# Moving the place of TensorE's loop jump, and of two DVE statistics steps, in a fused attention and quantised feed-forward kernel

**Profile.** How to read it: one execution, slowest core, us unless ns; L and a number is a source line. 1 busy time by engine, 2 the same in 40 slices (tenths; PEclk the granted TensorE clock), 3 DMA queues, 4 the chain that set the end, 5 groups by cost and what they waited for, 6 DMA issues and landing times.

```text
span 2237.6 us, 46878 instructions
## 1 busy us (share of the span) xinstructions
PE 2159.8 (97%) x16712; PEld 1048.1 (47%) x16712; DVE 1640.4 (73%) x3108; ACT 655.2 (29%) x1009; POOL 1216.9 (54%) x877
## 2 busy tenths in 40 slices
PE   3999999999999989999999999999999999999999
PEld 1444444444445444444444444444444444444444
DVE  6776767677767555777877877877877778778774
ACT  2233324333333322222222222222222322222221
POOL 2266667575656444555555555555555555555553
PEclk9999999999999999999999999999999999999999
DMA  9647566564756445333333333343343333333333
GB/s 254 182 117 183 140 155 150 135 175 119 184 120 182 108 137 185 71 86 87 81 86 83 80 90 82 79 92 82 76 95 78 80 92 76 86 86 78 89 70 71
DMA packets 449418, 251.82 MB, mean 113 GB/s; under 512 B 367282, under 2 KB 373938, under 8 KB 449300
## 3 DMA queue, kind: packets, MB, share of 16 engines
q1 hardware_dynamic: 448404, 246.99, 45.4%
q0 software_dynamic: 320, 0.97, 0.3%
q10 hardware_dynamic: 576, 2.10, 0.2%
HBM read 99.01 MB, written 59.77 MB: 71 GB/s over the span
## 4 chain that ended last, share of the span: by engine, by line
PE 94%; DVE 2%; issue 2%; DMA 1%; ACT 0%; POOL 0%; SPq 0%; DVEq 0%; ACTq 0%; POOLq 0%
PE acc L977 23%; PE prj L977 7%; PE prj L1346 7%; PE ops L1346 7%; PE acc L1327 5%; PE acc L1328 5%; PE acc L1331 5%; PE ops L1348 3%; PE prj L1348 3%; PE sps L1021 2%; PE sps L1332 2%; PE acc L1332 2%; PE sps L1330 2%; PE acc L1330 2%; PE acc L1329 2%; PE sps L1329 2%
## 5 line engine op out<-in xcount | busy, mean ns | idle before, releaser
L977 PE MATMUL acc<-late 128*128 128x512 f16 x2304 | 526.1, 387 | 35.3 <-issue 22.9
L977 PEld LDWEIGHTS acc<-late 128*128 128x128 f16 x2304 | 223.3, 99 | 307.3 <-issue 54.9
L208 POOL TENSOR_TENSOR qk<-qk,xh 128x1408 f32<-128x1408 f32 x64 | 165.6, 2588 | 230.1 <-DVE qk L245 230.1
L1221 DVE SCALAR_TENSOR_TENSOR qk<-acc,row_gains,xh 128x512 f32<-128x512 f32 x64 | 48.1, 751 | 260.2 <-ACT xh L1286 260.2
L203 POOL TENSOR_TENSOR qk<-qk,xh 128x1024 f32<-128x1024 f32 (+1 forms) x128 | 177.4, 1386 | 111.3 <-DVE xh L224 111.3
L213 POOL TENSOR_TENSOR v<-qk,v 128x1408 f16<-128x1408 f32 x64 | 183.0, 2859 | 100.3 <-ACT v L255 100.3
L1346 PE MATMUL prj<-late,qk 128*128 128x512 f16 x704 | 214.8, 379 | 0.7 <-DMA qk<-v 0.7
L1346 PE MATMUL ops<-late,qk 128*128 128x512 f16 x704 | 214.7, 379 | 0.0
L255 ACT ACTIVATE v<-qk 128x1408 f16<-128x1408 f32 x64 | 88.1, 1377 | 367.4 <-POOL qk L208 367.4
L1327 PE MATMUL acc<-late,turned 128*128 128x512 f16 x512 | 194.3, 379 | 0.4 <-DVE qk L1221 0.4
L1328 PE MATMUL acc<-late,turned 128*128 128x512 f16 x512 | 194.3, 379 | 0.0
(11 more groups left out here) (158 smaller groups left out, 4431.4 us busy)
## 6 DMA issues: line engine op xcount, KB each, us to landing
normed<-late SPq DMA_DIRECT2D x64, 256.0 KB, 2.7
res<-in_L_attn_x SPq DMA_DIRECT2D x64, 256.0 KB, 3.7
attended<-res SPq DMA_DIRECT2D x64, 256.0 KB, 2.6
raw<-normed SPq DMA_DIRECT2D x64, 256.0 KB, 2.7
v<-attended SPq DMA_DIRECT2D x64, 256.0 KB, 2.7
out<-v SPq DMA_DIRECT2D x64, 256.0 KB, 2.0
late<-in_L_attn_x SPq DMA_DIRECT2D x62, 256.0 KB, 3.9
ready<-turned SPq DMA_DIRECT2D x36, 256.0 KB, 2.7
```

Source lines behind the costliest of these rows:

```text
L208: pool.tensor_tensor(blocks(v), blocks(v), spread(s[3]), ALU.mult).then_inc(q["valued"], 1)
L977: last = pe.matmul(out, lhsT, rhs, start=(at == 0), stop=(at == n - 1))
```

**Starting point.**

- time, median of 3 runs: 2242.74 us (2240.18 to 2243.91)
- the profiled execution's own time: 2239.38 us
- its span: 2237.6 us
- PE busy: 2159.8 us (97%)
- DVE busy: 1640.4 us (73%)
- POOL busy: 1216.9 us (54%)
- ACT busy: 655.2 us (29%)
- chain that ended last: PE 94%, DVE 2%, issue 2%, DMA 1%

**Task.**

```python
def _L0_attn_ref(x, w_qkv, w_out, b_out):      # x: 8 x 1024 x 512, f32, layer-normed; 8 heads of 64
    qkv = x @ w_qkv
    idx = starts[:, None] + arange(4)[None, :]  # windows of 4 tokens, a new one every 2
    q, k, v = split(qkv[:, idx], 3, axis=-1)
    attn = softmax(einsum('bnqhd,bnkhd->bnhqk', q, k) * scale, axis=-1)
    y = einsum('bnhqk,bnkhd->bnqhd', attn, v).reshape(B, N, 4, C) @ w_out + b_out
    return zeros.at[:, idx.reshape(-1), :].add(y)

def _L0_ffn_ref(x, w_gate, w_up, w_down):       # fp4_linear quantises both operands in blocks of 16
    h = silu(fp4_linear(x, w_gate)) * fp4_linear(x, w_up)     # hidden size 1408
    return fp4_linear(h, w_down)

xn = _layernorm(x)
return x + _L0_attn_ref(xn, ...) + _L0_ffn_ref(xn, ...)
```

**Change tried.** On PE the steps "q3+ q4+ q5+ a4 q6+ q7+" go from the start of the loop's second list to the end of its first list (and of the head); the tail loses its leading "q3 q4 q5 q6 q7 a4'" correspondingly. The sequence of steps that PE executes stays the same; what differs is between which two steps the loop jumps: between a3 and q3+ before, between q7+ and v0+ after. On DVE, in the head alone, "t6 W0 t7 W1 n4 V0 V1" becomes "W0 W1 V0 V1 t6 t7 n4".

```diff
--- before.py
+++ after.py
@@ -852,7 +852,7 @@
             dve.wait_ge(m_step, 9)
 
         batches(dve,
-                "Z0 t0 t1 t2 t3 t4 t5 n0 n1 n2 n3 Q0 Q1 Q2 Q3 t6 W0 t7 W1 n4 V0 V1 V2 V3 V4 V5 M0 n5 M1 n6 t0+ n7 t1+ "
+                "Z0 t0 t1 t2 t3 t4 t5 n0 n1 n2 n3 Q0 Q1 Q2 Q3 W0 W1 V0 V1 t6 t7 n4 V2 V3 V4 V5 M0 n5 M1 n6 t0+ n7 t1+ "
                 "t2+ t3+ U0 t4+ Z1 M2 n0+ U1 M3 M4 U2 M5 m0 n1+ c0 k0 M6 u0 M7 z0 g0 M8 G0 g1 n2+ n3+ w0 w1 m1 t5+ c1 "
                 "w2 k1 t6+ u1 z1 t7+ H0 w3 m2 n4+ c2",
                 "u0 z0 R4' f4' t0+ t1+ t2+ t3+ f5' d7' R5' g1 w0 f6' n0+ n1+ n2+ w1 n3+ t4+ t5+ m1 c1 k1 w2 u1 z1 f7' "
@@ -1070,12 +1070,11 @@
 
         batches(pe,
                 "M0 q0 q1 q2 q3 q4 q5 q6 q7 v0 v1 v2 M1 s0 v3 q8 q9 q10 q11 q12 q13 q14 q15 v4 v5 s1 a0 M2 v6 v7 a1 "
-                "s2 a2 q0+ q1+ q2+ W0 a3",
-                "p6' v4 s1 a0 v5 a1 p7' v6 s2 v7 a2 q0+ q1+ q2+ a3",
-                "q3+ q4+ q5+ a4 q6+ q7+ v0+ p0 a5 v1+ s0+ p1 a6 v2+ p2 a7 v3+ q8+ q9+ q10+ q11+ p3 q12+ q13+ p4 a8 "
-                "q14+ p5 q15+",
-                "q3 q4 q5 q6 q7 a4' v0 v1 p0' s0 p1' a5' v2 v3 q8 a6' p2' a7' q9 p3' a8' q10 q11 q12 p4' q13 q14 q15 "
-                "v4 a0 v5 a1 s1 p5' v6 v7 s2 a2 p6' a3 a4 p7' a5 p0 p1 a6 p2 a7 p3 a8 p4 p5 p6 p7 F0 F1 F2",
+                "s2 a2 q0+ q1+ q2+ W0 a3 q3+ q4+ q5+ a4 q6+ q7+",
+                "p6' v4 s1 a0 v5 a1 p7' v6 s2 v7 a2 q0+ q1+ q2+ a3 q3+ q4+ q5+ a4 q6+ q7+",
+                "v0+ p0 a5 v1+ s0+ p1 a6 v2+ p2 a7 v3+ q8+ q9+ q10+ q11+ p3 q12+ q13+ p4 a8 q14+ p5 q15+",
+                "v0 v1 p0' s0 p1' a5' v2 v3 q8 a6' p2' a7' q9 p3' a8' q10 q11 q12 p4' q13 q14 q15 v4 a0 v5 a1 s1 p5' "
+                "v6 v7 s2 a2 p6' a3 a4 p7' a5 p0 p1 a6 p2 a7 p3 a8 p4 p5 p6 p7 F0 F1 F2",
                 {"q": project_qk, "v": project_v, "s": scores, "a": attend, "p": project_out, "M": column_tops, "W": out_ready,
                  "F": first_products})
```

**Forecast.** PE was taken to bound the attention loop. From 2242.7 us, 24 us (28 for five jumps less 4 for waits and what is left of the jump) and 1 us at the start gave 2217.7, so 2218 us; range 2209 to 2232.

**Outcome.** Change in run time: -1.4%.

The kernel after takes 2212.57 us (median of 4 runs, 2211.84 to 2213.88) against 2242.31 us for the kernel before in the same comparison (2240.18 to 2243.91). The ratio is 0.9863, 95% interval 0.9848 to 0.9877: 29.7 us or 1.4% faster. A second comparison on another occasion gave 0.9873 (0.9855 to 0.9892).

A forecast was written before the change was run, and what follows sets the result against it.

The forecast's parts named there:

- The main cause: Attention loop on PE: five jumps back between a3 and q3+ cause gaps, 20.7 us in all, then a low clock.
- That the gaps were the jump's and not something of that spot: Attention loop on PE: five gaps between a3 and q3+, without a visible releaser, were taken for the five jumps back.
- That long work hides the jump: Attention loop on PE: 24 matmuls, some 5 us, before the jump would bring back most of 28 us.
- The strongest way to the other side: PE's queue fills, the jump comes late; gap and low clock stay, plus 1 us wait a pass: 2248 us; slower 0.03.
- The example of the feed-forward loop: Feed-forward loop on PE: jumps behind 33 matmuls with 0.4 us idle for another reason, so long work hides a jump.
- the price of a jump: Attention loop on PE: about 4.1 us gap plus 1.5 us low clock, 5.6 us per jump, 28 us for five.
- The return of 4 us as new waits: Attention loop: 4 us taken off for waits on turned weights or prj's evacuation and for what is left of the jump.
- That the waits would be for turned attention weights: Attention loop: some gain returns as waits for turned weights or prj's evacuation, within the 4 us taken off.
- The start, counted as 1 us: Kernel start: W and V ahead on DVE make the low blocks ready earlier; 1 us gained.
- PE then waits for the last turned tile: Kernel start: the last tile's transpose queues in the same DMA traffic, so only 1 us is counted as gain.

**Why the prediction was right, and which of its terms were off.**

The forecast was 2218 us, within 2209 to 2232, and faster by 24 us in the loop and 1 us at the start. Measured were 2212.57 us, 29.7 us less than before. The main cause and its price were right; the gain at the start was put too low, and one example that the forecast leaned on did not show what it was taken for.

- **The main cause: the loop's jump on PE cost a standstill and then a slow clock, and it is now hidden behind 24 long matmuls.** This was forecast and is shown. With the jump's new place alone and everything else as before, the kernel took 2213.1 us beside 2239.5 us for the kernel before, ratio 0.9887. The five gaps of 20.7 us in all are gone, and PE's busy time fell by 5.9 us there (6.9 us in the kernel after) for the same matmuls.
- **That the gaps were the jump's and not something of that spot**: shown. Put directly behind another attend step, the jump brought back five gaps of 3.8 us on average, a granted clock of 0.50 to 0.58 behind four of them, and 2231.2 us beside 2239.5 for the kernel before; with DVE's new order and the jump at its old place it was 2235.5. What PE waits for can be seen as well: at all 25 jumps in the five traces in which it stands still there, one DMA packet of kind "instruction", 16 KB, starts 0.5 to 2.2 us after the last matmul of the attend step, and PE goes on 2.8 to 3.3 us after that start (once 3.7). The Trainium skill, page "Runtime: NRT & Kernel Launch", section "Instruction fetch mechanics", says that a taken branch out of the loaded pages stalls until its target has been fetched; the gaps at the jump and the packet in each of them, which both move with it, agree. That the packet is PE's own is inferred from this, as no view names its engine.
- **That long work hides the jump**: right, with little to spare. From the start of the attend step to the first matmul behind the jump it was 4.7 to 5.8 us at 15 jumps with nothing between, 4.1 to 4.9 us at the five behind the other attend step, and 4.4 to 4.7 us at five with 12 matmuls between. Attend and 24 matmuls are 5.8 us of work; in the kernel after, the 36 matmuls across the jump took the usual 7.94 us in four passes and 0.3 us more in the fifth. The strongest way to the other side, that the matmuls fill PE's queue and keep the jump late, came true in part: the instruction packet starts 0.9 to 1.0 us into the group behind attend with 12 matmuls ahead of the jump, and 2.3 to 3.0 us into it with 24. From there PE needed about 2.9 us in the kernels with a gap, and in most passes some 2.8 us of matmuls are left. Whether more matmuls ahead of the jump would hide more of it was not tried. The Trainium skill, page "Advanced Engine Details and Errata", section "Engine Queue Depths", gives TensorE 64 entries. By an estimate from that figure the 24 matmuls with their weight loads would fill 48 of them; the trace agrees in so far as the jump was passed while they ran, and no run shows how many were queued.
- **The example of the feed-forward loop**: this step failed. The forecast took from it that a jump behind long work is hidden, since that loop jumps behind 33 such matmuls and shows no idle time for it. But in the kernel before no instruction packet of 16 KB starts between 972 and 2152 us, over passes of some 43 us, so that nothing was fetched at that loop's jumps and there was nothing to hide. Its pass is short: some 212 matmuls are recorded in 42.8 us, beside 1248 in a pass of the attention loop. That long work hides a jump that does fetch is shown by the changed kernels alone; that the forecast was right here was luck, as far as it rested on this example.
- **The size of the loop's gain**: the price of a jump, 4.1 us of gap and 1.5 us of low clock, 28 us for five, was about right: the gaps were 20.7 us, and the five groups of matmuls behind them took 8.8 us more than at full clock, 29.5 us in all. The return of 4 us as new waits was right as a sum as well: in the kernel after PE waits in these passes 1.8 us for turned rows, 1.8 us for ACT and 0.7 us for DVE. The passes came out 24.1 us shorter in its trace, and 26.5 us with the jump moved alone. That the waits would be for turned attention weights was wrong: 3.6 of the 4.3 us are for turned rows from the DMA and for ACT's evacuation of v, and only the 0.7 us, DVE's evacuation of prj, were on the list.
- **The start, counted as 1 us, was the mis-sized term.** The step that failed is "PE then waits for the last turned tile": true, but that tile is there at about 31 us, not 35. PE's first qkv group began at 31.13 us instead of 35.96, 4.8 us earlier, and of that 4.0 us came out in the time instead of 1. With DVE's order alone the kernel took 2235.5 us beside 2239.5, ratio 0.9981 (0.9970 to 0.9992). Moving only the one statistics step that waited 8.25 us for its tile behind the weights gave 0.9983 (0.9972 to 0.9995), the same within the noise, so this wait was the reason. DVE runs its list in order: what needed nothing from that tile stood behind it.
- **Do the two parts add?** By the medians, 26.4 and 4.0 us give 30.4, near the 29.7 measured. But with both, PE reaches the end of the loop no earlier than with the jump alone (694.57 us and, in a second trace, 696.11 us, against 694.17 us), and waits more for turned rows on the way; from there to the end it takes 2 us less than with the jump alone. The timed intervals do not decide this, and it stays open.

The price of a gap is not in proportion to its length. With the jump behind a single qkv group PE stood still for about 1.1 us in each pass, the granted clock stayed at 1.00, and in its trace the passes took 492.3 us, beside 491.4 and 492.0 us in two traces of the kernel after. Its time was 2212.6 us, ratio 0.9892 (0.9876 to 0.9909), against 0.9863 (0.9848 to 0.9877) for the kernel after, so that a cost of a few us is not excluded. In the kernel before, the gaps of 4.0 to 4.4 us were each followed by 3.5 us at a granted clock of 0.50 to 0.61, that is in part or wholly at 1.2 GHz, the lower of the two levels. But with the jump behind the other attend step a gap of 3.36 us was followed by 1.00 and one of 3.46 us by 0.51. The Trainium skill, page "TensorE: Matmul & The Clock Gate", section "HAM oscillation — how this bites in real kernels", warns of kernels whose gaps send the clock back down each time round; the five low stretches behind the five jumps of the kernel before are that case.

**What to carry to other kernels.**

Put a hardware loop's jump on TensorE where the work already dispatched ahead of it lasts longer than the jump takes (here 4.1 to 5.8 us, from the start of the last short step), and never straight behind a burst of short matmuls; look for nearly equal gaps, one per pass, in the list of waits, whatever releaser they name, and for an instruction packet in the DMA view of each, and add the slow matmuls behind each to their price. On an engine that runs its steps in order, ask of every step that waits for a transfer what stands behind it without needing that transfer. A loop whose jump shows no gap tells you about hiding only if its trace has instruction packets at the jumps. When a gap is closed, compare the passes' length and not only the gap: the next waits, here 4.3 us of 28, show what bounds the loop next.

**What the runs showed that was not expected.**

- A gap of 1.0 to 1.4 us on PE left the granted clock at 1.00, and the next 24 matmuls took 5.35 us; a gap of 3.5 to 4.4 us was followed by 0.50 to 0.61 over 3.5 us, where 9 or 10 matmuls ran instead of 17 or 18. One of 3.36 us was followed by 1.00.
- Instruction packets are not rare: from 329.54 to 432.36 us, one pass of the kernel before, 12 of 16 KB start. PE's only listed wait in this stretch is the 4.1 us at the jump, so the other 11 cost it nothing.
- The releaser of a wait can change its name while the cause stays. The same gap of about 4 us was "issue" in the kernel before and "ACT qk L903" with the jump behind the other attend step, since ACT happened to finish something 0.2 to 1.0 us before PE went on.
- At the start the x tile that t7 waits for landed at 30.9 us in the kernel before and at 29.1 to 30.6 us in the others. Its load was issued at about 20 us, just before two transposes whose issue held SyncE for 7.9 to 9.6 us, and t7 started 0.3 to 0.4 us after that issue ended, in every trace. Where PE waits for turned rows, its first group started 2.4 us after it. This issue varies by nearly 2 us from run to run and belongs to no part of the change.
